# Projections of an attention layer: where the first normalisation's scale and shift are applied, and the order of Pool's adds and subtractions

**Profile.** The page is one execution under the profiler, slowest core; times in us unless marked ns, Lnnn a source line. Parts: engine busy times, 40 slices in busy tenths (PEclk is TensorE's granted clock), DMA queues, the critical chain, the costliest instruction groups (busy, mean ns, idle before and its releaser), DMA issues. The chain is left out here.

```text
span 2443.1 us, 38931 instructions
## 1 busy us (share of the span) xinstructions
PE 2206.5 (90%) x12968; PEld 1404.2 (57%) x12968; DVE 1711.2 (70%) x2748; ACT 1272.3 (52%) x2452; POOL 874.4 (36%) x1057
## 2 busy tenths in 40 slices
PE   7878999999999999988999699972999999999991
PEld 5762333333333333326777456652888888888891
DVE  8968787878778787825788778864555555555566
ACT  3332767777677777773233244431555555555552
POOL 3543321303121211212455422445344534444351
PEclk9985999999999999998999898885999999999996
DMA  6499116355261710004000100112554434454426
GB/s 213 143 201 131 28 62 105 92 111 90 87 105 71 148 71 36 10 1 134 1 0 0 34 0 1 35 41 84 184 182 136 145 133 140 153 181 135 143 74 219
DMA packets 140247, 235.78 MB, mean 97 GB/s; under 512 B 14817, under 2 KB 105569, under 8 KB 138657
## 3 DMA queue, kind: packets, MB, share of 16 engines
q1 hardware_dynamic: 124416, 181.18, 21.5%
q0 software_dynamic: 14544, 48.05, 11.2%
q10 hardware_dynamic: 1104, 4.20, 1.2%
HBM read 150.58 MB, written 82.42 MB: 95 GB/s over the span
## 5 line engine op out<-in xcount | busy, mean ns | idle before, releaser
L228 DVE TENSOR_REDUCE tile_max<-p_m 128x2 f32<-128x1024 f32 (+1 forms) x628 | 642.2, 1065 | 137.5 <-PE p_m L220 69.2
L929 ACT ACTIVATE probs<-p_s 128x512 f32<-128x512 f32 (+3 forms) x1280 | 596.2, 534 | 242.7 <-PE p_s L834 237.6
L2210 PE MATMUL p_up<-f_xT,f_w 128*128 128x512 f32 (+1 forms) x2304 | 464.3, 351 | 11.0 <-issue 6.4
L2210 PEld LDWEIGHTS p_up<-f_xT,f_w 128*128 128x128 f32 x2304 | 368.4, 188 | 64.3 <-issue 14.5
L776 POOL TENSOR_SCALAR_AFFINE_SELECT probs<-probs 128x128 f32<-128x128 f32 x512 | 145.6, 294 | 701.3 <-ACT probs L929 692.7
L834 PE MATMUL p_s<-qa,ka 99*128 99x512 bf16 (+3 forms) x1280 | 352.1, 351 | 12.7 <-ACT probs L929 6.9
L217 PE MATMUL p_m<-ka,qa 96*128 96x512 bf16 (+1 forms) x1256 | 353.3, 364 | 11.1 <-DVE tile_max L228 5.0
L2379 POOL TENSOR_TENSOR f_w<-f_raw,f_w 128x1024 fp32r<-128x1024 f32 x95 | 232.2, 2453 | 357.8 <-ACT f_w L2265 357.8
L848 PE MATMUL p_o<-probs,va 128*32 128x512 f32 (+3 forms) x2560 | 301.5, 541 | 1.8 <-issue 1.5
L2225 PE MATMUL p_y<-f_w,f_hidden 128*128 128x256 f32 x1872 | 251.1, 280 | 1.0 <-DVE f_hidden L2332 0.6
L217 PEld LDWEIGHTS p_m<-ka,qa 96*128 96x128 bf16 x1256 | 108.4, 99 | 238.2 <-DVE tile_max L228 133.8
(11 more groups left out here) (278 smaller groups left out, 2620.4 us busy)
## 6 DMA issues: line engine op xcount, KB each, us to landing
x_slots<-mods SPq DMA_DIRECT2D x73, 516.0 KB, 4.3
f_raw<-in_W SPq DMA_DIRECT2D x24, 1024.0 KB, 11.1
f_raw<-in_W1a SPq DMA_DIRECT2D x23, 1024.0 KB, 6.4
f_raw<-in_W1b SPq DMA_DIRECT2D x23, 1024.0 KB, 8.6
qk_scr<-parts SPq DMA_DIRECT2D x48, 256.0 KB, 2.8
qa<-qk_scr POOLq DMA_DIRECT2D x42, 256.0 KB, 15.8
ka<-qk_scr POOLq DMA_DIRECT2D x42, 256.0 KB, 17.5
v_scr<-wqkv_raw SPq DMA_DIRECT2D x32, 256.0 KB, 3.8
```

What stands on the lines that cost most here:

```text
L228: return nc.vector.tensor_reduce(out=k.tile_max[:, 2 * hp:2 * hp + 2, i, bank], in_=products[:, :, 0:width], op=ALU.max, axis=AX.X)
L929: nc.scalar.activation(probs[:, (buf * UNITS + n) % NPROBS, h, lo:CH], p_s[:, s_bank(("exp", HG * n + h), buf), lo:CH], ACT.Exp, scale=DH ...
L2210: last = nc.tensor.matmul(p_up[:, f % 2, ab, 0:size], w1[:, wh, ab * KT + kt, f * P:(f + 1) * P], xT[:, t % 2, xh, kt, 0:size], start=(kt, ...
```

**Starting point.**

| what | value |
|---|---|
| time, median of 3 | 2437.87 us |
| profiled execution: span | 2443.1 us |
| first product of chunk 0 starts | 24.43 us |
| DVE busy, 60 to 80 us | 19.83 of 20 us |
| PE busy, 60 to 80 us | 17.10 of 20 us |
| ACT busy, 60 to 80 us | 6.57 of 20 us |
| Pool busy, 60 to 80 us | 11.01 of 20 us |
| DMA share, 60:80, 120:140, 140:160, 160:180 us | 0.46, 0.83, 0.94, 0.95 |
| one part converted by ACT, 128x1024 (L472, L476) | 1058 ns |
| Pool's subtraction (L340), mean of one | 2221 ns |
| value product L557, 120 matmuls, 60 to 150 us | 15.2 us busy |
| transposition L525, 40 matmuls, 60 to 150 us | 5.5 us busy |
| attention's own first product | 188.61 us |

**Reference program.**

```python
x = L0_attn_X                                # 2 x 2048 x 256, fp32
mod = (silu(c) @ wmod).reshape(2, 6, 1, -1)  # per batch entry: sa, ca, ga, sb, cb, gb
h = layernorm(x) * (1 + ca) + sa
Q, K, V = h @ W_q.T, h @ W_k.T, h @ W_v.T
Qr, Kr = rope(Q), rope(K)                    # 16 heads of 16
x = x + ga * causal_attention(Qr, Kr, V) @ W_o.T
...                                          # further blocks, untouched
```

**Patch.** DVE's `norm` (one pass of subtract and multiply by row statistics, then a multiplication and an addition of whole chunks) is replaced. ACT centres and scales the rows ahead of the transposition (`center`: four activations with a bias and a scale per partition). Behind the transposition the features lie on partitions, and ACT applies scale and shift as it rounds to the high part; it then computes high part minus shift into `hT_base`, and DVE computes the low part as PSUM times scale minus `hT_base`, in two halves. Scale and shift are needed transposed, so PE computes them so in a small product at the start (`modulate_T`); four of the six products that are left of the modulation move behind the query products of chunk 0 (two stay ahead of it; before, all six were ahead). DVE's and Pool's orders change: statistics run three chunks ahead, Pool does the subtraction of a chunk's keys behind the next chunk's query addition, and ACT's work on the keys' parts moves to the next chunk, and with it the three issues of the first stage's loads.

```diff
-        halves = [(0, 0), (1, 0), (0, 1), (0, 2), (1, 1), (1, 2)]
+        halves = [(0, 1), (0, 2), (1, 1), (1, 2)]
+        STATS_AHEAD = 3
 # Pool
                 def chunk(i, par):
                     add(i, 0)
-                    if i + 2 < NCH:
-                        deviation(i + 2)
+                    if not first(i):
+                        split_off(i - 1, 1)
+                    if i + STATS_AHEAD < NCH:
+                        deviation(i + STATS_AHEAD)
                     split_off(i, 0)
                     add(i, 1)
-                    split_off(i, 1)
 # DVE
-                def norm(i):
+                def mean_in_deviations(i):
                     dve.wait_ge(rstd_ready, i + 1)
-                    if not first(i):
-                        dve.wait_ge(turned, i)
-                    normalize(nc, k, c, i, h[:, :, :], k.mod(0, i // CPS, CA), k.mod(0, i // CPS, SA), h_ready)
+                    nc.vector.scalar_tensor_tensor(out=minus_mean[:, rows_of(i)], in0=k.mean[:, rows_of(i)], scalar=-1.0,
+                                                   in1=k.rstd[:, rows_of(i)], op0=ALU.mult, op1=ALU.mult).then_inc(mean_ready, 1)
                 def rest_of_hT(i, par):
-                    dve.wait_ge(hT_high, i + 1)
-                    nc.vector.tensor_tensor(hT[:, par, LO, :, :], p_t[:, :, :], hT[:, par, HI, :, :],
-                                            ALU.subtract).then_inc(hT_ready, 1)
+                    for kt in range(KT):
+                        dve.wait_ge(hT_based, KT * i + kt + 1)
+                        last = nc.vector.scalar_tensor_tensor(
+                            out=hT[:, par, LO, kt, :], in0=p_t[:, kt, :], scalar=scale_T[:, kt, i // CPS:i // CPS + 1],
+                            in1=hT_base[:, kt, :], op0=ALU.mult, op1=ALU.subtract)
+                    last.then_inc(hT_ready, 1)
                 def chunk(i, par):
-                    if not last_chunk(i):
-                        norm(i + 1)
+                    if i + 2 < NCH:
+                        mean_in_deviations(i + 2)
                     if first(i):
                         dve.wait_ge(trig_loaded, 16)
-                    else:
+                    rotate(i, 0, range(1))
+                    if not first(i):
                         split(i - 1, 1)
-                    rotate(i, 0, range(2))
-                    if not last_chunk(i):
-                        rest_of_hT(i + 1, 1 - par)
-                    if i + 2 < NCH:
-                        statistics(i + 2)
+                    rotate(i, 0, range(1, 2))
+                    if i + STATS_AHEAD < NCH:
+                        statistics(i + STATS_AHEAD)
+                    split(i, 0)
+                    if last_chunk(i):
+                        rotate(i, 1, range(2))
+                        return
                     rotate(i, 1, range(1))
-                    split(i, 0)
+                    rest_of_hT(i + 1, 1 - par)
                     rotate(i, 1, range(1, 2))
 # ACT
+                def center(i):
+                    act.wait_ge(mean_ready, i + 1)
+                    if not first(i):
+                        act.wait_ge(turned, i)
+                    for u in range(TPC):
+                        t = i * TPC + u
+                        last = nc.scalar.activation(h[:, u, :], k.x[:, t, :], ACT.Identity, bias=minus_mean[:, t:t + 1],
+                                                    scale=k.rstd[:, t:t + 1])
+                    last.then_inc(h_ready, 1)
                 def round_hT(i, par):
                     act.wait_ge(turned, i + 1)
-                    nc.scalar.activation(hT[:, par, HI, :, :], p_t[:, :, :], ACT.Copy).then_inc(hT_high, 1)
+                    b = i // CPS
+                    for kt in range(KT):
+                        nc.scalar.activation(hT[:, par, HI, kt, :], p_t[:, kt, :], ACT.Identity, bias=shift_T[:, kt, b:b + 1],
+                                             scale=scale_T[:, kt, b:b + 1]).then_inc(hT_high, 1)
+                    for kt in range(KT):
+                        act.wait_ge(hT_high, KT * i + kt + 1)
+                        nc.scalar.activation(hT_base[:, kt, :], hT[:, par, HI, kt, :].bitcast(F32), ACT.Identity,
+                                             bias=minus_shift_T[:, kt, b:b + 1]).then_inc(hT_based, 1)
                 def chunk(i, par):
+                    if not first(i):
+                        split_first(i - 1, 1)
+                    if not last_chunk(i):
+                        center(i + 1)
+                    if not first(i):
+                        split_second(i - 1, 1)
+                    if not last_chunk(i):
+                        take_v(i)
+                    split_first(i, 0)
                     if not last_chunk(i):
                         round_hT(i + 1, 1 - par)
-                        take_v(i)
-                    split(i, 0)
-                    split(i, 1)
-                    if isinstance(i, int) and CPS <= i < CPS + 3:
-                        load_first_stage(i - CPS)
+                    split_second(i, 0)
+                    if CPS <= i - 1 < CPS + 3:
+                        load_first_stage(i - 1 - CPS)
 # PE
                     product(i, par, 0)
                     if first(i):
+                        for n in range(2, len(halves)):
+                            modulate(n)
+                def modulate_T():
+                    pe.wait_ge(c_ready, 1)
+                    pe.wait_ge(wm_loaded[0], 16)
+                    for which in (SA, CA):
+                        for kt_out in range(KT):
+                            d = which * D + kt_out * P
+                            for kt in range(KT):
+                                last = nc.tensor.matmul(pm_T[:, which, kt_out, :], wm[:, kt, d:d + P], silu_c[:, kt, :],
+                                                        start=kt == 0, stop=kt == KT - 1)
+                    last.then_inc(mod_T_product, 1)
...
```

More of the change, by code:

```diff
@@ L240, in projections @@
         hT = m.sb("hT", [P, 2, 2, KT, CH], F32R)
+        hT_base = m.sb("hT_base", [P, KT, CH])
+        scale_T, shift_T, minus_shift_T = (m.sb(n, [P, KT, B]) for n in ("scale_T", "shift_T", "minus_shift_T"))
+        minus_mean = m.sb("minus_mean", [P, NT])
         rot = m.sb("rot", [P, 2, 2, KT, CH])
@@ L254, in projections @@
         pm = p_v[:, :, :].rearrange("p u d -> p (u d)").rearrange("p (n c) -> p n c", n=2)
+        pm_T = p_qk[:, 0, 0, 0:2 * KT * B].rearrange("p (s k b) -> p s k b", s=2, k=KT)
         early = [p_t[:, :, :], p_qk[:, 0, :, :]]
-        halves = [(0, 0), (1, 0), (0, 1), (0, 2), (1, 1), (1, 2)]
+        halves = [(0, 1), (0, 2), (1, 1), (1, 2)]
+        STATS_AHEAD = 3
         c_loaded, wm_loaded = m.sem("c_loaded"), [m.sem(f"wm_loaded{n}") for n in range(2)]
@@ L260, in projections @@
         mod_product, mod_copied = m.sem("mod_product"), m.sem("mod_copied")
+        mod_T_product, mod_T_ready, mean_ready = m.sem("mod_T_product"), m.sem("mod_T_ready"), m.sem("a_mean_ready")
         ve_ready, rstd_ready = m.sem("a_ve_ready"), m.sem("a_rstd_ready")
@@ L264, in projections @@
         h_ready, turned, hT_high, hT_ready = m.sem("a_h_ready"), m.sem("a_turned"), m.sem("a_hT_high"), m.sem("a_hT_ready")
+        hT_based = m.sem("a_hT_based")
         qk_psum, v_psum = m.sem("a_qk_psum"), m.sem("a_v_psum")
@@ L359, in _ @@
                 pool.wait_ge(ones0_set, 1)
-                deviation(0)
-                deviation(1)
+                for i in range(STATS_AHEAD):
+                    deviation(i)
                 all_chunks(chunk)
+                split_off(NCH - 1, 1)
             @block.vector
@@ L376, in add_one, with take_mods_T @@
                     c.step(nc.vector.tensor_scalar(k.mods[0][:, :, which, :], k.mods[0][:, :, which, :], 1.0, None, ALU.add))
-                def norm(i):
+                def mean_in_deviations(i):
                     dve.wait_ge(rstd_ready, i + 1)
-                    if not first(i):
-                        dve.wait_ge(turned, i)
-                    normalize(nc, k, c, i, h[:, :, :], k.mod(0, i // CPS, CA), k.mod(0, i // CPS, SA), h_ready)
+                    nc.vector.scalar_tensor_tensor(out=minus_mean[:, rows_of(i)], in0=k.mean[:, rows_of(i)], scalar=-1.0,
+                                                   in1=k.rstd[:, rows_of(i)], op0=ALU.mult, op1=ALU.mult).then_inc(mean_ready, 1)
+                def take_mods_T():
+                    dve.wait_ge(mod_T_product, 1)
+                    nc.vector.tensor_copy(shift_T[:, :, :], pm_T[:, SA, :, :]).then_inc(mod_T_ready, 1)
+                    nc.vector.tensor_scalar(minus_shift_T[:, :, :], pm_T[:, SA, :, :], -1.0, None, ALU.mult).then_inc(mod_T_ready, 1)
+                    nc.vector.tensor_scalar(scale_T[:, :, :], pm_T[:, CA, :, :], 1.0, None, ALU.add).then_inc(mod_T_ready, 1)
                 def rest_of_w(n):
@@ L430, in _ @@
                 statistics(0)
-                dve.wait_ge(mod_copied, B)
```

(39 more changed lines are left out.)

**Outcome.** Change in run time: -0.4%.

The changed kernel took 2427.91 us (median of 4 runs, 2425.44 to 2430.24), the kernel before in the same comparison 2438.87 us (4 runs, 2437.28 to 2440.19): a ratio of 0.996, 95% interval 0.9948 to 0.9971, about 11 us. The profiled execution has a span of 2425.1 us. The span of before, 2443.1 us, was that of an execution some us slower than the timed ones, in code that the change leaves alone; so the two traces are compared up to attention's own first product, which comes at 179.82 us instead of 188.61.

A forecast was written before the change was run, and what follows sets the result against it. VectorE was taken to bound each chunk before, TensorE and a loop through other engines after, at 16 us. Start 1 us and six periods 16, less 5 at the end, give 12 us less: 2426 us, range 2419 to 2433.

The forecast's parts named there:

- VectorE sets the pace, and 7.7 us a chunk leave it: In each projection chunk, VectorE limits; the change takes away the 5.3 us row pass and two 1.2 us whole-chunk passes.
- VectorE then needs 11.2 us: VectorE's work per chunk after the change, with 0.3 us added back for a small product and the halved low part.
- TensorE and a loop through ScalarE and Pool make it 16 us a chunk, 2.65 less: New chunk period: TensorE's work 16 us, the loop through the other engines 15.1 us and some handovers; before, 18.65 us.
- The start gains 1 us: At the start, first product about 5 us earlier, less about 4 us for four modulation products inside chunk 0.
- Six periods give 16 us, and the last chunk starts 17 us earlier: Over six chunk periods, 2.65 us less each gives 16 us; with the start's 1 us, the last chunk starts 17 us earlier.
- The end gives back 5 us: Before the early maxima, later issue of the first stage's loads (13.5 us into chunk 7, against 9) and DMA crowding cost 5 us.
- Behind it, everything shifts as it is: After the wait for the first stage's loads, the rest of the kernel moves earlier unchanged, with no further gain or loss.

**Why the prediction was right in direction and size, and where its steps missed.**

The forecast was 2426 us, 12 us less, in a range of 2419 to 2433; measured were 2427.91 us, 11 us less. Up to attention's start the traces show 8.8 us.

The main cause of the gain is VectorE's relief. Before, it was busy 19.83 of 20 us and the chunk took 18.65 us; without its normalisation the chunk takes 15.84 us. With the old passes put back on VectorE, and nothing else altered, the period was 19.2 us, attention started 22.2 us later than in the changed kernel (202.02 instead of 179.82), and the kernel took 12 us more than before the change. The second cause, needed for it, is Pool's order: with Pool's old order in the changed kernel the period was 17.8 us and the kernel took 3.4 us less than before, instead of 11. Statistics three chunks ahead, ScalarE's new order and the moved modulation products were not taken out one by one, so no run shows their shares.

Point by point:

- **VectorE sets the pace, and 7.7 us a chunk leave it.** Right by the profile's busy time. But of the 5.3 us of row passes only 1.4 were its own: four of them took 1.38 us at 16.01 us in the kernel before, with Pool idle, and 5.28 us at 60.47 us, where Pool's subtraction and addition ran from 60.59 to 65.28 us. Added alone to the changed kernel, the row passes took 3.46 us and lengthened the period from 15.8 to 16.7 us; an equal amount of statistics instructions took 1.40 us and left it at 15.8. The profile counts the wait for Pool as busy. The Trainium skill, page "SBUF — State Buffer", section "Who interferes with whom", says that VectorE and GpSimd share a pair of ports which one instruction holds for its whole length, against VectorE's two-port modes and against its instructions with two SBUF inputs when GpSimd reads SBUF. By that rule the row pass and the small additions wait and the statistics do not; the traces agree, at 2487 ns for the longest of the row passes against 399 for the shortest.
- **VectorE then needs 11.2 us.** It was 13.4. This term was mis-sized: two additions of 128x4 numbers inside the statistics, 0.15 us each when nothing is in the way, took 1.15 and 2.13 us beside Pool in each of the four chunks from 50 to 100 us; in the kernel before they took 0.95 and 0.15 us, so they account for the 2.2 us. They stand ahead of the subtraction that the key rotation and the low part follow, and TensorE waits about 0.8 us a chunk for that low part; no run took them out, so that they cause this wait is read from the order alone. ScalarE's own instructions showed no such stretching: its row passes took 2.07 us for four in all chunks.
- **TensorE and a loop through ScalarE and Pool make it 16 us a chunk, 2.65 less.** Measured 15.84, in part by luck: TensorE's own work was 15.0 us, 1 us less than the forecast, and the rest is the wait for the low part. With Pool's old order it was 17.8, which fits a loop nearly as long as the period.
- **The start gains 1 us.** It lost 1. The first product came 4.0 us earlier (20.44 instead of 24.43), but the query products of chunk 1 came 1.0 us later (40.81 instead of 39.79). What stands inside chunk 0 is two modulation products, not four: four products are left of six, and two stay ahead. They took 3.6 us all the same, near the 4 us forecast; TensorE stood another 0.7 us for ScalarE's copies of them and 0.7 us for chunk 1's low part, and the forecast had neither wait.
- **Six periods give 16 us, and the last chunk starts 17 us earlier.** This is where the sum failed most: the six periods gave 13.8 us and the last chunk started 12.8 us earlier (137.95 instead of 150.77). The forecast took 18.65 and 16 us for all six; they averaged 18.50 before and 16.19 after, the first 16.60 and the last 17.84. In that last one ScalarE waited 3.40 and 1.03 us for stores, VectorE's subtraction 7.07 us for ScalarE, and TensorE 2.83 us for the low part. With the loads issued earlier in ScalarE's order TensorE's wait was 0.34 us and the period 15.3.
- **The end gives back 5 us.** Right in size: it gave back 5.6. The forecast had the last issue 13.5 us into the last chunk against 9; it was 16.1 against 11.4, both 2.5 us off in the same direction, so the difference was 4.7 us. From issue to first use it was 12.9 us instead of 12.1.
- **Behind it, everything shifts as it is.** The early maxima passed 1.5 us faster (12.8 us from their first product to attention's, instead of 14.4). TensorE's work on the last chunk took 6.5 us less as well (15.7 instead of 22.2), which the sum had not; nothing was won by it, as TensorE then stood 13.4 us for the loads.

What the forecast left on the table is the place of the issue. With the three groups of loads issued earlier in ScalarE's order, ahead of the value copy, the queries' parts and the next chunk's rounding, the kernel took 2418.74 us, 20.4 less than its before, and attention started 10.1 us earlier: those 10 us are what the place of issue costs. Issued a whole chunk earlier they gained less (16.1 us below before), because ScalarE then waited 9.17 us for stores.

By the traces the forecast was 3.2 us too high: the start missed by about 2.0, the six periods by 2.2 and the end by 0.6, and the maxima's 1.5 us went the other way. That the medians' 11 us stand closer to 12 is luck as far as this sum goes. The 2 us between the 8.8 of the traces and the 11 of the medians lie within the spread of single runs (the kernel before alone went from 2431.6 to 2442.0 us in 14 runs), and no run here settles them.

**What to carry to other kernels.**

Where VectorE looks full, compare the same instruction at a time when Pool is idle: an instruction whose length follows Pool's is waiting, and it is the first to move to ScalarE or to replace by a form that does not wait. When a stage is sped up, look at what is issued at its end in the order of a busy engine: an issue that hangs behind the last work of that engine moves less than the stage does. Here the stage's last product moved by 19.3 us and the issue by 8.1. Move such an issue in small steps: 10.8 us earlier gained 10.1 us, and a whole chunk earlier only 2.8, as other waits for stores then took its place.

**What the runs showed of the hardware that was not expected.**

- An addition of 128x4 numbers on VectorE took up to 2.13 us where Pool had begun a 128x1024 instruction 0.07 us before. Between two of Pool's instructions in a row, at 66.9 us, VectorE got one operation of 0.15 us through before it waited again.
- Four statistics instructions of 128x256 took 1.40 us beside Pool's addition and without it, while four subtract-and-multiply passes over rows of the same shape took 1.38 us alone and 3.4 to 5.3 us beside Pool.
- The last load of the first stage, 1 MB behind four of 256 KB, took 12.1, 12.9 and 12.1 us from its issue to its first use in three kernels, whether its issue came at 162, 154 or 143 us. Issued at 139.5 us, a whole chunk earlier, it took 13.4 us to land.
- After a wait of 2.83 us TensorE's granted clock was 0.57 from 138 to 142 us, so for a part at the lower of its two levels, 1.2 GHz, and 48 products took 12.80 us; after a wait of 0.34 us it was 1.00 and they took 11.18. A wait alone did not decide it: with Pool's old order the 24 products behind a wait of 2.81 us took 5.75 us, as elsewhere.
